# Where the first expert tiles stand among the last attention products

**Profile.** The page is one execution under the profiler, slowest core; times in us unless marked ns, Lnnn a source line. Parts: engine busy times, 40 slices in busy tenths (PEclk is TensorE's granted clock), DMA queues, the critical chain, the costliest instruction groups (busy, mean ns, idle before and its releaser), DMA issues.

```text
span 679.0 us, 23204 instructions
## 1 busy us (share of the span) xinstructions
PE 648.5 (96%) x9322; PEld 554.7 (82%) x9322; DVE 527.8 (78%) x1565; ACT 440.8 (65%) x878; POOL 247.3 (36%) x273
## 2 busy tenths in 40 slices
PE   5999999999999999999999999999989999999995
PEld 4778878888888888788888888887768989999983
DVE  4877788887888788888878887888887788666675
ACT  4665785579457757865794577567546566666646
POOL 6300014035214312340352143123306557766664
PEclk9999999999999999999999999999999999999999
DMA  8430010011101000100111010001031233354536
GB/s 257 123 68 3 2 33 18 18 34 34 33 11 53 21 18 18 49 18 18 33 34 33 11 38 6 17 19 33 2 106 48 64 101 125 98 161 131 169 129 185
DMA packets 46953, 40.27 MB, mean 59 GB/s; under 512 B 9152, under 2 KB 41536, under 8 KB 46848
## 3 DMA queue, kind: packets, MB, share of 16 engines
q1 hardware_dynamic: 37264, 25.78, 13.5%
q0 software_dynamic: 4784, 10.39, 4.5%
q10 hardware_dynamic: 4800, 2.62, 1.4%
HBM read 23.12 MB, written 15.66 MB: 57 GB/s over the span
## 4 chain that ended last, share of the span: by engine, by line
PE 65%; DVE 20%; ACT 10%; issue 3%; DMA 0%; DVEq 0%; POOL 0%; ACTq 0%; POOLq 0%
PE banks_o L764 9%; PE banks_sc L592 5%; PE banks_o L572 4%; DVE work L1307 3%; PE banks_o L584 3%; PE bank_u L605 3%; PE bank_q L457 3%; PE bank_u L565 3%; PE bank_q L459 3%; DVE work L1323 3%; PE bank_q L458 3%; ACT work L947 2%; PE bank_k L457 2%; PE banks_sc L457 2%; PE banks_sc L459 2%
## 5 line engine op out<-in xcount | busy, mean ns | idle before, releaser
L1775 POOL DMA_INDIRECT routed_rows<-routed,slot x64 | 63.3, 989 | 143.4 <-DVE slot L1303 92.0
L870 ACT ACTIVATE work<-bank_u 128x384 f32<-128x384 f32 x64 | 31.5, 492 | 78.2 <-PE bank_u L605 77.9
L1323 DVE TENSOR_TENSOR work<-banks_sc,causal 128x1024 f32<-128x1024 f32 x64 | 77.7, 1213 | 0.0
L764 PE MATMUL banks_o<-w,work 128*128 x624 | 76.2, 275 | 0.0
L764 PEld LDWEIGHTS banks_o<-w,work 128*128 128x128 f32 x624 | 72.9, 192 | 0.3 <-issue 0.2
L572 PE MATMUL banks_o<-v_aug,work 128*64 128x65 f32 x2048 | 70.6, 221 | 0.0
L572 PEld LDWEIGHTS banks_o<-v_aug,work 128*64 128x64 f32 x2048 | 65.3, 138 | 0.0
L1307 DVE SCALAR_TENSOR_TENSOR work<-bank_k,work 128x512 f32<-128x512 f32 x64 | 44.1, 689 | 21.6 <-ACT work L947 21.6
L1307 DVE SCALAR_TENSOR_TENSOR work<-bank_q,work 128x512 f32<-128x512 f32 x64 | 43.7, 683 | 20.3 <-ACT work L941 20.1
L592 PE MATMUL banks_sc<-work 64*64 64x128 f32 (+1 forms) x2048 | 55.7, 246 | 0.2
L1765 POOL TENSOR_TENSOR gT_lo<-work,gT_hi 128x512 fp32r<-128x512 f32 x28 | 37.1, 1346 | 50.3 <-DVE gT_hi L1237 50.3
(11 more groups left out here) (339 smaller groups left out, 1819.9 us busy)
## 6 DMA issues: line engine op xcount, KB each, us to landing
work<-in_L_attn_x SPq DMA_DIRECT2D x16, 256.0 KB, 3.0
work<-routed_rows SPq DMA_DIRECT2D x20, 132.0 KB, 2.2
xg_more<-routed_rows SPq DMA_DIRECT2D x19, 132.0 KB, 2.2
stage<-in_L_ffn_w SPq DMA_DIRECT2D x8, 256.0 KB, 2.6
moe_input<-routed SPq DMA_DIRECT2D x8, 256.0 KB, 2.7
work<-moe_input ACTq DMA_DIRECT2D x8, 256.0 KB
v_aug<-expert_results SPq DMA_DIRECT2D x4, 512.0 KB, 6.7
out<-work SPq DMA_DIRECT2D x6, 256.0 KB, 3.0
```

The source lines that it names most:

```text
L764: mm = pe.matmul(Y[t % 2][:, blk(k)], hTe[t % 2][:, f, blk(k)], w2[:, bass.ds(e[t] * F + f * D, D)], start=(f == 0), stop=(f == NF - 1))
L1323: dve.tensor_tensor(am_all.rearrange("p (x m) s -> p x (m s)", m=2), sc_banks.rearrange("p (x s) -> p x s", s=2 * P), causal[:, :, :].rear ...
L1775: pool.indirect_dma_start(rows_d, bass.IndirectOffsetOnAxis(slot[:, k, c:c + 1], 0), routed[:, c, k, :], None).then_inc(sct, 16)
```

**Starting point.**

| | us |
|---|---|
| median of 3 runs | 681.87 (680.88 to 682.73) |
| the profiled execution | 680.83, span 679.0 |
| TensorE busy | 648.5 (96%) |
| VectorE busy | 527.8 (78%) |
| ScalarE busy | 440.8 (65%) |
| GpSimd busy | 247.3 (36%) |
| TensorE busy in 500 to 510 us of the span | 7.79 of 10 |
| TensorE busy in 550 to 560 us of the span | 8.45 of 10 |

**Computes.**

```python
def _L0_attn_ref(x, ...):          # phi = elu + 1, 16 heads of 64
    def _linear_attention(x, Wq, Wk, Wv, Wo):
        Q, K, V = phi(x @ Wq), phi(x @ Wk), x @ Wv
        num, den = causal sums of (Q K^T) V and of Q K^T
        return (num / den) @ Wo
    x = x + _linear_attention(_layernorm(x, ln1_g, ln1_b), Wq, Wk, Wv, Wo)
    h = _layernorm(x, ln2_g, ln2_b)
    return x + gelu(h @ Wf1) @ Wf2

def _L0_ffn_ref(x, ...):
    gate = softmax(xf @ gate_w + gate_b)
    topv, topi = top_k(gate, 2)
    topv = topv / topv.sum(-1)
    # acc += (relu(xf @ w1e + b1e) @ w2e + b2e) * ce   for each expert e

x = _layernorm(x + _L0_attn_ref(x))
x = _layernorm(x + _L0_ffn_ref(x))
```

**Modification.** Tile 0's rows are turned in the last attention step, and `layer1(0)` and `layer1(1)` stand before and behind the last `otr`. From `y_t` on the last sequence's chain stands about half a tile further on in every engine's order. `plan_classes` moves from before the top-two search to behind `place`, the search moves ahead of `bias2(7)`, and the table for Exp is asked for before `x3_copy`. The ring's first four buffers are now those outside the attention's space, and only the fifth load waits for the last phi. The definitions of `expert` and `rows_t` move up unchanged.

```diff
--- before.py
+++ after.py
@@ -150,7 +150,7 @@
         assert EARLY <= TWO_ROWS // WIDE - (E - 1)
         xg_more = sb("xg_more", [P, RING // 2 * 2 * ROW])
         xg = [take(2 * ROW, 8 * T if n == 0 else None) for n in range(RING // 2)]
-        xg = xg + [xg_more[:, n * 2 * ROW:(n + 1) * 2 * ROW] for n in range(RING // 2)]
+        xg = [xg_more[:, n * 2 * ROW:(n + 1) * 2 * ROW] for n in range(RING // 2)] + xg
         xg = [a.rearrange("p (k w) -> p k w", k=2) for a in xg]
         ring_end = spot[0]
         MS = TOKENS // WIDE
@@ -404,8 +404,9 @@
             sp.dma_start(b2_rows, b2_d.rearrange("e f -> (e f)").partition_broadcast(P)).then_inc(ld_b2, 16)
             sp.wait_ge(plan, PLAN_ROWS)
             sp.wait_ge(sct, 16 * 2 * CH * (B - 2))
-            sp.wait_ge(k_phi, PAIRS * B)
             for t in range(EARLY - 1):
+                if t == RING // 2:
+                    sp.wait_ge(k_phi, PAIRS * B)
                 load_tile(t)
                 if t == 13:
                     store_x3(B - 1)
@@ -610,6 +611,20 @@
 
             def b_free(g):
                 pe.wait_ge(k_phi, min(g + 2, B * PAIRS))
+
+            X, L, Y, R, S = bank[0], bank[2:4], bank[5:7], bank[1], bank[7]
+
+            def expert(t):
+                return pe.value_load(tile_e[0:1, t:t + 1], min_val=0, max_val=E - 1)
+
+            def rows_t(t):
+                n = t % RING
+                if t >= 1:
+                    pe.wait_ge(xt_lo, t)
+                pe.wait_ge(ld_xg[n], 16 * (t // RING + 1))
+                for k in range(2):
+                    mm = pe.transpose(X[:, blk(k)], xg[n][:, k, 0:D], ident[:, :])
+                mm.then_inc(xt_mm, 1)
 
             def step(b, p):
                 g = b * PAIRS + p
@@ -687,6 +702,9 @@
                 elif not last:
                     pe.wait_ge(h_lo, b + 2)
                     v_proj(1 - b % 2, 0, p - CH)
+                if not nxt:
+                    pe.wait_ge(lg_sb, B - 1)
+                    rows_t(0)
                 if g > 0:
                     otr(g - 1)
 
@@ -729,20 +747,6 @@
 
 
 
-            X, L, Y, R, S = bank[0], bank[2:4], bank[5:7], bank[1], bank[7]
-
-            def expert(t):
-                return pe.value_load(tile_e[0:1, t:t + 1], min_val=0, max_val=E - 1)
-
-            def rows_t(t):
-                n = t % RING
-                if t >= 1:
-                    pe.wait_ge(xt_lo, t)
-                pe.wait_ge(ld_xg[n], 16 * (t // RING + 1))
-                for k in range(2):
-                    mm = pe.transpose(X[:, blk(k)], xg[n][:, k, 0:D], ident[:, :])
-                mm.then_inc(xt_mm, 1)
-
             def layer1(t):
                 pe.wait_ge(w1_now_hi, t + 1)
                 pe.wait_ge(w1_now_lo, t + 1)
@@ -803,34 +807,33 @@
             ranks(B - 2, bkB)
             wo_acc(g_last - 1)
             across(g_last)
-            rows_t(0)
-            otr(g_last)
-            rows_t(1)
             pe.wait_ge(ld_w2_b1, 32)
             pe.wait_ge(w1lo, E)
             layer1(0)
+            rows_t(1)
+            otr(g_last)
+            layer1(1)
             wo_acc(g_last)
             rows_t(2)
-            layer1(1)
+            layer2(0)
             pe.wait_ge(cnt_sb, B)
             y_t(b, R)
-            layer2(0)
+            layer1(2)
             rows_t(3)
-            layer1(2)
             layer2(1)
+            layer1(3)
+            rows_t(4)
             h2_t(b, S)
-            rows_t(4)
-            layer1(3)
             layer2(2)
+            layer1(4)
+            rows_t(5)
             ffn1_three()
-            rows_t(5)
-            layer1(4)
+            layer2(3)
             ffn1_last()
-            layer2(3)
+            layer1(5)
+            rows_t(6)
             pe.wait_ge(gelu_sb, b * NF + 2)
             ffn2(b, R)
-            rows_t(6)
-            layer1(5)
             layer2(4)
             y2_t(b, S)
             rows_t(7)
@@ -1088,40 +1091,39 @@
                 act.dma_start(xc[:, i, :, :], x3_d[i * T:(i + 1) * T, :].rearrange("(c p) d -> p c d", p=P)
                               ).then_inc(ld_x3, 16)
 
+            rows_hi(0)
             act.wait_ge(w1lo, E)
             w1_stage(0)
             w1_stage(1)
-            rows_hi(0)
-            ot_high(B * PAIRS - 1)
-            rows_hi(1)
             act.wait_ge(ld_w2_b1, 32)
             hidden_relu(0)
+            rows_hi(1)
+            ot_high(B * PAIRS - 1)
             w1_stage(2)
+            hidden_relu(1)
             y_copy(b)
             rows_hi(2)
-            hidden_relu(1)
             w1_stage(3)
-            rows_hi(3)
             weigh(0)
             hidden_relu(2)
-            scale2(b, S)
-            rows_hi(4)
-            h2_copy(b)
+            rows_hi(3)
+            w1_stage(4)
             weigh(1)
             hidden_relu(3)
-            w1_stage(4)
-            gelus(b, (0, 1), (bkF, R))
+            rows_hi(4)
+            scale2(b, S)
+            h2_copy(b)
+            w1_stage(5)
             weigh(2)
-            gelus(b, (2,), (bkF, R, S))
+            hidden_relu(4)
             rows_hi(5)
-            hidden_relu(4)
+            gelus(b, (0, 1, 2), (bkF, R, S))
+            weigh(3)
             gelus(b, (NF - 1,), (bkF,) * NF)
-            weigh(3)
-            w1_stage(5)
             w1_stage(6)
+            hidden_relu(5)
             rows_hi(6)
             y2_copy(b, R)
-            hidden_relu(5)
             weigh(4)
             rows_hi(7)
             w1_stage(7)
@@ -1130,6 +1132,7 @@
             rows_hi(8)
             w1_stage(8)
             hidden_relu(7)
+            exp_table()
             x3_copy(b, R)
             rows_hi(9)
             weigh(6)
@@ -1629,42 +1632,42 @@
             g_last = B * PAIRS - 1
             ot_low(g_last - 1)
             states(g_last)
-            normalise(g_last)
-            place(B - 2, bkB)
             dve.wait_ge(w1lo, E)
             w1_stage(0)
             rows_lo(0)
-            ot_low(g_last)
+            normalise(g_last)
             w1_stage(1)
-            rows_lo(1)
             dve.wait_ge(ld_w2_b1, 32)
             hidden_relu(0)
+            rows_lo(1)
+            ot_low(g_last)
+            place(B - 2, bkB)
             w1_stage(2)
+            hidden_relu(1)
             rows_lo(2)
-            residual1_tail()
-            hidden_relu(1)
+            w1_stage(3)
             dve.wait_ge(ld_b2, 16)
             bias2(0)
-            w1_stage(3)
+            residual1_tail()
+            hidden_relu(2)
             rows_lo(3)
             norm2(b)
-            hidden_relu(2)
             bias2(1)
             w1_stage(4)
+            hidden_relu(3)
             rows_lo(4)
             low2(b)
-            hidden_relu(3)
             bias2(2)
+            w1_stage(5)
+            hidden_relu(4)
+            rows_lo(5)
             for f in range(NF - 1):
                 g_parts(f)
-            rows_lo(5)
-            hidden_relu(4)
+            bias2(3)
             g_parts(NF - 1)
-            bias2(3)
-            w1_stage(5)
-            rows_lo(6)
             w1_stage(6)
             hidden_relu(5)
+            rows_lo(6)
             bias2(4)
             residual2_tail()
             rows_lo(7)
@@ -1680,13 +1683,13 @@
             w1_stage(9)
             logits(b, S)
             hidden_relu(8)
-            plan_classes()
+            top2(b)
             bias2(7)
-            top2(b)
             rows_lo(10)
             w1_stage(10)
             hidden_relu(9)
             place(b, R)
+            plan_classes()
             fill_padding()
             plan_padding()
             bias2(8)
@@ -1883,14 +1886,13 @@
                 pool.wait_ge(c_ve, nth)
                 pool.tensor_tensor(u_rs[:, u, 0:n], u_ve[:, u, 0:n], neg_half[:, 0:n], ALU.pow).then_inc(c_r, 1)
 
-            scatter_two(b - 1, 0)
+            scatter_chunk(b - 1, 0)
             twice(b)
             rstds(1, b)
-            store(0)
-            scatter_chunk(b - 1, 2)
-            store(1)
-            scatter_chunk(b - 1, 3)
-            for t in range(2, 5):
+            for t in range(CH - 1):
+                store(t)
+                scatter_chunk(b - 1, t + 1)
+            for t in range(CH - 1, 5):
                 store(t)
             routed_free(b)
             rstds(2, b)

```

**Estimate beforehand.** It took TensorE to be bound by short waits for VectorE where the change acts, and busy from 600 us on. 1.1 - 0.6 + 1.4 = 1.9 us took 681.9 to 680.0 us, range 678.0 to 681.8.

**After the run.** The kernel needs nearly the same time, 0.26% more.

| | before | changed |
|---|---|---|
| median, us | 681.87 (680.52 to 682.84, 12 runs) | 683.65 (682.85 to 684.06, 12 runs) |
| ratio to before, 95% interval | 1 | 1.0026 (1.0018 to 1.0035) |
| the profiled execution, us | 680.83, span 679.0 | 684.10, span 682.1 |
| TensorE busy, us | 648.5 | 649.4 |

The change made the kernel slower by 1.8 us. The forecast was 680.0 us with a range of 678.0 to 681.8.

What follows compares the result with a forecast made beforehand.

Steps and rivals of the forecast that it cites:

- where TensorE has some slack: After the ranks: the five plan operations move there, where TensorE was said to have slack; no term in the sum.
- the search: Before the top-two search: plan operations, bias2(7) and the Exp table load leave its front; 1.4 us gained.
- The early tiles: Tile 0's first layer before the last transposes fills waits of 0.88 and 0.95 us; 0.9 to 1.3 us stays.
- The GELU term: At the fourth GELU, now behind tile 3's weighing, which waits for its bias: 0.5 to 0.8 us of new waiting.
- its rival: Last sequence's half-tile delay makes TensorE wait, plan delays tile 11: 3.5 us lost, 2.5 gained, 682.9 us; no separate chance.

**Why the prediction was wrong.**

The forecast was a gain of 1.9 us (680.0 us); the kernel became 1.8 us slower, 683.65 us.

**The main cause** is the place of the five plan operations (`plan_classes`). The change put them behind `place`, and so in front of bias2(8), the bias of tile 8 on VectorE. On bias2(8) hangs ScalarE's weighing of tile 8, behind that in ScalarE's order the copy of tile 11's rows, behind that VectorE's low part of these rows, and TensorE waits for it before it turns tile 12. The changed kernel has a wait of 1.82 us there that the kernel before has not. Moving these five operations alone, from behind `place` to behind bias2(7), brought the wait to 0.54 us and the time to 681.5 us, ratio 0.9993 (0.9979 to 1.0007) to the kernel before. The kernel before with only the plan, the search and the Exp table reordered took 684.84 us, ratio 1.0045 (1.0027 to 1.0063); part of that was a lower clock in code that the edit did not touch. The change with these three put back, so the half-tile shift and the early tiles alone, took 681.55 us, ratio 1.0001 (0.9990 to 1.0012).

**The step that failed** is the sentence that the plan operations would stand after the ranks "where TensorE has some slack". The sum had no term for it. The slack was never worked out, though the trace of the kernel before has the rows. There VectorE ended tile 11's rows at 557.16 + 0.42 = 557.58 us, and TensorE came for them at 558.23 us: 0.65 us of slack. The change took from it 1.94 us by the later bias2(8) (555.71 to 557.65), and another 0.6 us because TensorE came earlier. 0.65 - 1.94 - 0.6 = -1.9 us, and the trace has 1.82. Of the 1.94 us the five operations are 1.27 (555.55 to 556.82). Another 0.42 come from bias2(7): it now stands behind the search, at 551.52 instead of 550.46 us, and tile 10's rows and what follows them are late by the same chain. The two padding operations took 0.25 us longer.

Place by place, the changed kernel against the kernel before. Each stretch begins and ends where both have done the same work, measured from the end of TensorE's wait for the last mask:

| stretch | forecast, us | measured, us |
|---|---|---|
| to tile 1's second layer | +1.1 | +1.41 |
| from there to tile 10's rows (the fourth GELU) | -0.6 | -2.06 |
| from there to the ranks (the search) | +1.4 | +1.70 |
| from there to tile 10's second layer (the plan) | no term | -3.01 with the clock up |
| sum | +1.9 | -1.96 |

**The gain at the ranks was real but was not kept.** The wait of 1.55 us before the ranks went, as forecast: TensorE reached them 1.05 us earlier than before, and 1.66 us earlier than with the half-tile shift alone. The forecast was 1.4. But VectorE was busy for 4.65 of the 5 us from 550 to 555 in the kernel before, so there was little room for its work in any order. With the plan moved to its better place tile 10's second layer still started no earlier than without the search's gain (57.19 and 57.14 us from the fixed point). Whether a third order would keep the gain was not tried.

**The early tiles** were forecast at 0.9 to 1.3 us, and the lead was 15.37 - 13.96 = 1.41 us. The new wait before tile 1's first layer was forecast at about 0.7 us and measured 1.05, so the sum came near only because something else was left out: the kernel before had one more wait of 0.22 us there, and a wait costs TensorE more than the idle time in the brackets. Products of 512 columns last 0.40 us and start 0.23 us apart; behind a wait this overlap is lost. Where the bracket has 1.37 us, before the fourth part of `ffn2`, the next product came 535.23 - 533.46 - 0.23 = 1.54 us late.

**The GELU term was too small.** The forecast was 0.5 to 0.8 us; the wait before the fourth part of `ffn2` is 1.37 us, 1.54 with the lost overlap. The mechanism is the one named: the fourth GELU stands behind the weighing of tile 3, this waits for the tile's bias, and the bias stands behind three pairs of splits. The lines of the changed kernel, ScalarE and then VectorE:

```profile
527.12 1.28 ACT L905 ACT_TABLE_LOAD   x1
...
532.81 0.70 ACT L1075 ACTIVATE work<-work,xg_more 128x128 f32<-128x128 f32 x2 [2.82 <-DVE work L1582]
533.42 0.57 ACT L905 ACTIVATE work<-banks_sc 128x512 f32<-128x512 f32 x1
```

```profile
532.37 0.41 DVE L1582 TENSOR_TENSOR work<-banks_o,stage 128x256 f32<-128x256 f32 x1
534.02 0.43 DVE L1592 CAST gT_hi<-work 128x512 fp32r<-128x512 f32 x1 [1.24 <-ACT work L905]
534.49 0.69 DVE L1181 TENSOR_TENSOR gT_lo<-work,gT_hi 128x512 fp32r<-128x512 f32 x1
```

ScalarE sat idle for 2.82 us, though TensorE had ended the fourth product at 530.11 us, until the bias was written behind three pairs of splits. What the term missed is that the table load, too, starts later, 527.12 instead of 524.69 us, because the weighing of tile 2, a relu and a copy of rows now stand before it. This wait and smaller losses used up the lead of the early tiles: by tile 10's rows the changed kernel was 46.57 - 45.92 = 0.65 us behind the kernel before.

So at the ranks the balance was 1.05 us of gain where the forecast had 1.9, and by tile 10's second layer it was a loss of 1.96 us (3.18 us in an execution in which the clock fell). The forecast had both mechanisms in its rival (waits of TensorE from the half-tile delay, and "the plan delays tile 11"), with 682.9 us, but kept that time outside its range. Its chances were another matter: a time within 0.3% of 681.9 had 0.46, and the measured 0.26% lies there.

**The clock** was not in the forecast. Behind the same waits of 1.8 and 0.44 us it fell to 0.50 in one profile of the changed kernel, which cost 59.70 - 58.48 = 1.22 us, and stayed at 1.00 in another. The main cause does not rest on it. With the first wait filled by unread products the timed ratio was 1.0027, with both filled 1.0022, against 1.0026 and 1.0030 without, so most of the loss stays when the waits are filled; a share of some tenths of a us is not excluded. One thing stays open: moving the five operations gave back 2.1 us of the timed median, and the profiles with the clock up show 1.3 of it (58.48 to 57.19 us).

**What to carry to other kernels.**

Before small work of a helping engine is moved behind a point, follow its next results in every engine's written order to the place where the bounding engine comes for one, and subtract: slack there, less the work moved in, less the lead that the change itself gives. An in-order engine passes a delay on through results that nobody needs yet (here a bias, whose reader stands before a copy that is needed at once). A good place for such work is where its own engine waits anyway: in a wait of 1.03 us of VectorE the same five operations put off the next rows by 0.14 us, and in front of the bias they made the kernel 2.1 us slower than there.

**What the runs showed of the hardware.**

TensorE's clock fell after the same waits in some executions and not in others: after 1.82 and 0.44 us (granted clock 0.50 in one profile of the changed kernel, 1.00 in another) and after 0.88 and 0.95 us (0.50 in the kernel with only the plan, the search and the Exp table reordered, 1.00 in the kernel before, from the same code). A fall cost 1.2 us in the first place and 1.6 in the second, near the size of the change studied, so one profile of each kernel can't be subtracted without a look at the clock. The Trainium skill, TensorE: Matmul & The Clock Gate, "What's actually happening", says that the window in which the chip judges TensorE's activity runs freely and isn't set anew when a kernel starts; by that rule the same wait can meet it differently. These traces are in keeping with it (1.00 and 0.50 behind the same waits), but no run shows that this is the reason.

A switch of ScalarE's function table cost the load and no more: in the changed kernel the load took 1.28 us from 544.75 us, and the next activation started at 546.04. The Trainium skill, ScalarE: Activation LUTs, "What ACT_TABLE_LOAD costs", gives 1283 ns for the load, which agrees, and adds a drain of about 1380 ns, which is not seen here.
